# Causal masks of a 512-token attention: two bf16 matmuls per score block, or VectorE and GpSimd

### What is the reference?

```python
# x: 4 sequences of 512 tokens, 128 channels
x = x + 0.5 * ffn(layernorm(x))        # two layers of local attention and MLP (not touched)
x = x + attn(layernorm(x))             # the change acts here
x = x + 0.5 * ffn(layernorm(x))        # not touched

def attn(x, W_attn, b_attn, W_proj, b_proj):      # 16 heads of 8 channels
    q, k, v = jnp.split(x @ W_attn.T + b_attn, 3, axis=-1)
    q, k, v = to_heads(q), to_heads(k), to_heads(v)
    q, k = q * f, k * f
    att = jnp.einsum('bhqd,bhkd->bhqk', q, k) * (1.0 / math.sqrt(HD))
    att = jnp.where(causal, att, jnp.finfo(att.dtype).min)      # tril of 512 x 512
    att = jax.nn.softmax(att, axis=-1)
    y = jnp.einsum('bhqk,bhkd->bhqd', att, v)
    return y.transpose(0, 2, 1, 3).reshape(Bs, Ts, Cs) @ W_proj.T + b_proj
```

### What was edited?

The second matmul goes from both products. VectorE's reduction of a piece becomes one fused instruction that adds a mask (384 columns of zeros and the triangular block, bf16, aligned at the right) and takes the maximum, one for each head and query tile; it writes the masked scores back to PSUM. In the second product nothing is masked ahead of the exponential; GpSimd then sets the exponentials of later keys to zero in the diagonal blocks, in four instructions for each pair, and the value product waits for GpSimd instead of ScalarE. GpSimd's other work in the stage (parts of the split of q and k) is put between those calls.

```diff
@@ -43,6 +43,7 @@
 HO = [0, 114, 228]
 NH, HD = 16, DIM // 16
 BIG = -1e30
+LOWEST = -3e38
 ARENA = 27216
 TWO_ONES = float(np.array([0x3F803F80], np.uint32).view(np.float32)[0])
 
@@ -50,8 +51,8 @@
 
 C_ID, C_CEN, C_ONE, C_F = 0, 128, 256, 384
 C_KEPT = C_F + 2 * SEQ
-C_MF, C_MS, C_CS, C_CT = (C_KEPT + 128 * i for i in range(4))
-C_COS = C_KEPT + 512
+C_MF, C_MS, C_CS = (C_KEPT + 128 * i for i in range(3))
+C_COS = C_KEPT + 384
 C_SIN = C_COS + 2 * SEQ // 2
 C_ALL = C_SIN + 2 * SEQ // 2
 
@@ -82,7 +83,6 @@
     c[:, C_MF:C_MF + 128] = np.where(np.concatenate([start, second]), 0, BIG)
 
     c[:, C_CS:C_CS + 128] = np.where(i[None, :] <= i[:, None], 0, BIG)
-    c[:, C_CT:C_CT + 128] = np.where(i[None, :] >= i[:, None], 0, BIG)
 
     half = np.arange(0, DH, 2, dtype=np.float32)
     inv = (np.float32(1.0) / np.float32(10000.0) ** (half / np.float32(DH))).astype(np.float32)
@@ -135,8 +135,9 @@
 
         C = sb("C", [128, C_KEPT])
         ident, centre, mean = C[:, 0:128], C[:, 128:256], C[:, 256:384]
-        cb = sb("cb", [128, 5, 128], BF)
-        identb, mask_start, mask_inner, mask_qk, mask_kq = (cb[:, i, :] for i in range(5))
+        cb = sb("cb", [128, 3, 128], BF)
+        identb, mask_start, mask_inner = (cb[:, i, :] for i in range(3))
+        causal = sb("causal", [128, SEQ], BF)
         cc = sb("cc", [128, 2])
         xT = sb("xT", [128, BATCH, SEQ])
         yT = sb("yT", [128, BATCH, SEQ + 2])
@@ -332,6 +333,7 @@
         m_m4 = sem("m_m4")
         m_st = sem("m_st")
         m_exp = sem("m_exp")
+        m_causal = sem("m_causal")
         m_pv = sem("m_pv")
         m_osb = sem("m_osb")
         m_ot = sem("m_ot")
@@ -764,7 +766,7 @@
                     tr(bank[0:16, 0:128], mx[:, g, :], ident).then_inc(m_t, 1)
                 if what == "pv":
 
-                    pe.wait_ge(m_exp, 6 * (n + 1))
+                    pe.wait_ge(m_causal, 2 * (n + 1))
                     pe.wait_ge(m_vp, b + 1)
                     for kt in range(TILES):
                         for j in range(4):
@@ -797,9 +799,8 @@
                 for col, h, qt in s_units(n)[i]:
                     w = 128 * (qt + 1)
                     o = PS[:, 5 + u % 2, col:col + w]
-                    mm(o, qstb[k][0:72, h, 128 * qt:128 * qt + 128], kstb[k][0:72, h, 0:w],
-                       start=True, stop=False)
-                    last = mm(o[:, w - 128:w], identb, mask_qk, start=False, stop=True)
+                    last = mm(o, qstb[k][0:72, h, 128 * qt:128 * qt + 128], kstb[k][0:72, h, 0:w],
+                              start=True, stop=True)
                 last.then_inc(m_s, 1)
 
             def st_unit(n, i):
@@ -811,9 +812,8 @@
                     pe.wait_ge(m_exp, 3 * (n - 1) + i + 1)
                 for bank, col, h, kt in st_units(n)[i]:
                     w = SEQ - 128 * kt
-                    mm(PS[:, bank, col:col + w], kstb[k][0:75, h, 128 * kt:128 * kt + 128],
-                       qstb[k][0:75, h, 128 * kt:SEQ], start=True, stop=False)
-                    last = mm(PS[:, bank, col:col + 128], identb, mask_kq, start=False, stop=True)
+                    last = mm(PS[:, bank, col:col + w], kstb[k][0:75, h, 128 * kt:128 * kt + 128],
+                              qstb[k][0:75, h, 128 * kt:SEQ], start=True, stop=True)
                 last.then_inc(m_st, 1)
 
             def drain(block_no, j):
@@ -1330,8 +1330,9 @@
 
             def masks():
                 V.tensor_copy(cb[:, 0, :], ident)
-                V.tensor_copy(cb[:, 1:5, :], CS[:, 0:512].rearrange("p (i n) -> p i n", i=4)).then_inc(
-                    masks_done, 1)
+                V.tensor_copy(cb[:, 1:3, :], CS[:, 0:256].rearrange("p (i n) -> p i n", i=2))
+                V.memset(causal[:, 0:SEQ - 128], 0.0)
+                V.tensor_copy(causal[:, SEQ - 128:SEQ], CS[:, 256:384]).then_inc(masks_done, 1)
 
             def weights():
                 dve.wait_ge(w_ps, 1)
@@ -1463,15 +1464,11 @@
                 dve.wait_ge(m_s, u + 1)
                 if i == 0 and n >= 8:
                     dve.wait_ge(m_t, n // 2 - 3)
-                if i in (0, 2):
-                    o = c + 4 * (i // 2) + 3
-                    last = V.reduce_max(m[:, o:o + 1], bank, AX)
-                elif i in (1, 3):
-                    o = c + 4 * (i // 2)
-                    V.reduce_max(m[:, o + 2:o + 3], bank[:, 0:384], AX)
-                    last = V.reduce_max(m[:, o:o + 1], bank[:, 384:512], AX)
-                else:
-                    last = V.reduce_max(m[:, c + 1:c + 6:4], bank.rearrange("p (a n) -> p a n", a=2), AX)
+                for col, h, qt in s_units(n)[i]:
+                    w, o = 128 * (qt + 1), c + 4 * (h % 2) + qt
+                    scores = bank[:, col:col + w]
+                    last = V.tensor_tensor_reduce(scores, scores, causal[:, SEQ - w:SEQ], 1.0, LOWEST, ALU.add,
+                                                  ALU.max, m[:, o:o + 1])
                 last.then_inc(m_max, 1)
 
             def drain(block_no, j):
@@ -1633,19 +1630,39 @@
             zero_layers()
             layers(0)
 
-            def parts(b):
+            def first_rest(b):
 
                 pool.wait_ge(m_p1, b + 1)
                 P.tensor_tensor(qkf, qkf, partb[:, 0, :, :], ALU.subtract).then_inc(m_r1, 1)
+
+            def second_rest(b):
                 pool.wait_ge(m_p2, b + 1)
                 P.tensor_tensor(partb[:, 2, :, :], qkf, partb[:, 1, :, :], ALU.subtract).then_inc(m_p3, 1)
 
-            parts(0)
+            def drop_later_keys(n):
+
+                k = 2 * (n % 3)
+                pool.wait_ge(m_exp, 3 * (n + 1))
+                for row in range(k, k + 2):
+                    own = pe_s[:, row, 896:1024]
+                    P.affine_select(own, own, [[1, 128]], ALU.is_ge, 0.0, base=0, channel_multiplier=-1)
+                    first = pe_s[:, row, 0:128]
+                    own = bass.AP(first.tensor, first.offset, [list(first.ap[0]), [512, 3], [1, 128]])
+                    last = P.affine_select(own, own, [[0, 3], [1, 128]], ALU.is_ge, 0.0,
+                                           base=0, channel_multiplier=-1)
+                last.then_inc(m_causal, 1)
+
+            first_rest(0)
+            second_rest(0)
             pool.wait_ge(x_ready, 8)
             pool.wait_ge(m_p3, 1)
             set_slot(1)
-            for b in range(1, BATCH):
-                parts(b)
+            for r in range(LAG, ROUNDS):
+                if r in (4, 10, 18):
+                    first_rest(r // 8 + 1)
+                drop_later_keys(r - LAG)
+                if r in (4, 10, 18):
+                    second_rest(r // 8 + 1)
             pool.wait_ge(w_again, 16 * LAYERS)
             P.tensor_tensor(wq_low[:, :, :].bitcast(FR), wq_in, wqkv_s[:, :, :], ALU.subtract).then_inc(w_split, 1)
             pool.wait_ge(m_pv, 4 * BATCH)
```

### Where does the old version spend its time?

The page is one execution under the profiler, slowest core; times in us unless marked ns, Lnnn a source line. Parts: engine busy times, 40 slices in busy tenths (PEclk is TensorE's granted clock), DMA queues, the critical chain, the costliest instruction groups (busy, mean ns, idle before and its releaser), DMA issues. The chain is left out here.

```text
span 1105.6 us, 23922 instructions
## 1 busy us (share of the span) xinstructions
PE 970.3 (88%) x8487; PEld 667.3 (60%) x8487; DVE 814.5 (74%) x1365; ACT 675.4 (61%) x1839; POOL 435.6 (39%) x355
## 2 busy tenths in 40 slices
PE   6778999989999986789999997789999999999966
PEld 3666667676676745245656553676766767676652
DVE  4788879797787873476867754887877978788752
ACT  3457677767766754334655464577677667777742
POOL 3455456354554632210100004573645436364510
PEclk8789999999999998769989899899999999999996
DMA  7001000010100100211202010010101001000110
GB/s 220 21 20 29 20 19 19 20 30 21 30 19 19 28 9 16 81 44 46 71 19 88 3 59 10 20 25 17 27 20 28 20 20 31 19 19 20 28 34 15
DMA packets 30476, 36.06 MB, mean 33 GB/s; under 512 B 5527, under 2 KB 21191, under 8 KB 30407
## 3 DMA queue, kind: packets, MB, share of 16 engines
q1 hardware_dynamic: 28935, 34.62, 12.0%
q10 hardware_dynamic: 1152, 0.52, 0.2%
q0 software_dynamic: 320, 0.01, 0.0%
HBM read 7.68 MB, written 1.05 MB: 8 GB/s over the span
## 5 line engine op out<-in xcount | busy, mean ns | idle before, releaser
L998 ACT ACTIVATE arena<-PS,arena 128x128 f32<-128x128 f32 x512 | 180.3, 378 | 146.4 <-DVE arena L1252 146.4
L1564 POOL TENSOR_TENSOR arena<-arena,sinT 128x512 f32<-128x512 f32 x128 | 187.5, 1486 | 187.3 <-DVE arena L1209 187.3
L1583 POOL TENSOR_TENSOR arena<-arena 128x1024 f32<-128x1024 f32 x64 | 121.4, 1897 | 71.2 <-DVE arena L1260 71.2
L620 PEld LDWEIGHTS PS<-arena 128*64 128x64 f32 x1024 | 112.3, 139 | 44.5 <-issue 40.2
L620 PE MATMUL PS<-arena 128*64 128x128 f32 x1024 | 126.4, 277 | 13.8 <-DVE arena L1244 12.2
L622 PE MATMUL PS<-arena 128*64 128x128 f32 x1024 | 127.7, 279 | 0.0
L1577 POOL TENSOR_TENSOR arena<-arena 128x256 f32<-128x256 f32 x64 | 70.0, 1094 | 145.0 <-DVE arena L1223 141.5
L622 PEld LDWEIGHTS PS<-arena 128*64 128x64 f32 x1024 | 112.2, 139 | 0.0
L998 ACT ACTIVATION_READ_ACCUMULATOR arena<-PS,arena 128x1 f32 x512 | 111.1, 217 | 0.0
L597 PE MATMUL PS<-C,arena 128*128 128x128 f32 x512 | 70.4, 282 | 37.2 <-POOL arena L1577 29.1
L578 PE MATMUL PS<-wqkv_s,h_in 128*128 128x512 f32 x192 | 90.0, 469 | 11.8 <-DVE h_in L1191 8.1
(11 more groups left out here) (154 smaller groups left out, 2169.9 us busy)
## 6 DMA issues: line engine op xcount, KB each, us to landing
arena<-arena SPq DMA_DIRECT2D x128, 128.0 KB, 2.3
arena<-nsq SPq DMA_DIRECT2D x72, 128.0 KB
arena<-in_L_ffn_wqkv_dram SPq DMA_DIRECT2D x4, 768.0 KB, 5.8
out_dram<-arena SPq DMA_DIRECT2D x4, 256.0 KB, 2.3
arena<-constants_dram SPq DMA_DIRECT2D x1, 768.0 KB, 6.8
arena<-arena SPq DMA_DIRECT2D x48, 4.0 KB, 1.7
w_s<-in_L_ffn_w_dram SPq DMA_DIRECT2D x1, 682.0 KB, 8.1
arena<-in_L_attn_x_dram ACTq DMA_DIRECT2D x8, 64.0 KB, 3.5
```

The source lines that it names most:

```text
L620: mm(o[0:64].rearrange("p (a c) -> p a c", a=2), qz[:, h, 0:64], split, start=False, stop=h % 4 == 3)
L998: last = A(p_s[:, k, h, :], sc_ps[:, h * 128:(h + 1) * 128], ACT.Exp, bias=nmax[:, k, h:h + 1], accum_out=den[:, k, h:h + 1])
L1564: last = P.tensor_tensor(rs[:, 512 * c:512 * c + 512].rearrange("p (h a d) -> p h a d", h=HEADS, a=2), swapped, sinT[:, L % 2, j, c, :].re ...
L1583: P.tensor_tensor(p_s[:, k, :, :], p_s[:, k, :, :], rden[:, k, :].rearrange("p (h o) -> p h o", o=1).broadcast_to((128, HEADS, 128)), ALU. ...
```

### What were the times without the change?

| what | value |
|---|---|
| measured, median (lowest to highest) | 1103.16 us (1101.59 to 1109.63) |
| the profiled execution's own time, its span | 1108.2 us, 1105.6 us |
| TensorE busy | 970.3 us (88%) |
| VectorE busy | 814.5 us (74%) |
| ScalarE busy | 675.4 us (61%) |
| GpSimd busy | 435.6 us (39%) |
| mean granted clock of TensorE | 0.943 |
| maxima over 512 keys (L1468): first and last start | 460.1 us, 650.4 us |

### What did the forecast say?

TensorE was taken as the bound in the attention's quick stretches, passing to VectorE after the change. Rounds of about 5.6 instead of 6.0 us, 32 x 0.4 = 13 us, gave 1090 us, range 1071 to 1111.

### What happened to the run time?

New time over old: 1.0075, so slower.

With the change the kernel took 1116.12 us (median of 16 runs, 1110.99 to 1121.48), and the kernel before, measured again beside it, 1108.66 us (16 runs): a ratio of 1.0075, 95% interval 1.0049 to 1.0100. It became slower by three quarters of a per cent. The profiled execution has a span of 1117.9 us at a mean granted clock of 0.935.

What follows compares the result with a forecast made beforehand.

Steps and rivals of the forecast that it cites:

- They delay the product with the values only a little: 512-token attention: GpSimd's four selections, on a nearly idle engine, hold the value products up only a little; no size given.
- GpSimd's price: 512-token attention: four selections, priced from 292 ns for 128 elements, cost GpSimd roughly 2 us a round.
- At most 30 us: 512-token attention: dropping 16 mask matmuls a round saves TensorE about 0.9 us at full clock, at most 30 us in all.
- VectorE's price: 512-token attention: eight fused masked maxima take 4.4 us a round against 3.7 for seven reductions, 0.7 us more.
- Nearly all from the stretches at the lower clock: 512-token attention, 32 rounds: the 13 us gain comes nearly all from stretches where the granted clock is lower.
- the other side: Attention rounds: maxima a third dearer, or 4 us selections plus lower TensorE clock; 0.6 us more a round, 1122 us; over 1% slower 0.17.

### Why was the prediction wrong?

The prediction was 1090 us, in a range of 1071 to 1111, by rounds of 5.6 instead of 6.0 us, 13 us less than the 1103 us known then. The kernel became 0.75% slower (1116.12 against 1108.66 us). Below, the rounds are the stretch of the 512-token attention from the first row maximum to the last, and the tail is what follows, to the end of its last normalisation.

**The main cause of the loss: GpSimd's selections in the tail of the stage.** The rounds with scores came out even (191.7 us before, 192.3 after). Behind them, with no more scores to fill TensorE, the last two products of the exponentials with the values (value products) stand directly behind the selections, and the tail went from 22.0 to 28.4 us. With TensorE's masks put back for the last four pairs of heads alone, everything else as changed, the tail was 21.9 us and the kernel took 0.9999 of the time before (0.9982 to 1.0016) instead of 1.0075. With GpSimd's selections but plain maxima, the tail was 26.6 us.

**"They delay the product with the values only a little": this step failed.** GpSimd's price was right: "roughly 2 us a round" was forecast and 1.6 us measured (2 x 292 + 2 x 520 ns). The slack was read from the middle of the stage, where TensorE has the scores of later pairs to go on with, and was taken for the whole. In the tail there are none. Of its 6.4 us, 2.6 are longer gaps between the three value products, and 1.7 are the last product, which took 4.05 instead of 2.36 us after TensorE had stood idle for 3.48 us instead of 1.61. In the three kernels with selections on the last pairs, that product took 4.05 or 4.06 us behind such a gap; in those without, 2.36. The other 2.1 us are the first product, 4.50 instead of 2.36 us at a granted clock of 0.50. They are not shown to come from the selections: those were done 0.24 us before it started, and the clock had fallen just before, where TensorE had waited 0.79 us for the last of the fused maxima.

**"At most 30 us" of TensorE from the masks: mis-sized as a gain.** The forecast counted 0.9 us of TensorE less a round at full clock and twice that at half. At full clock that is 28 us for the 32 rounds, so by its own doubling 30 was no upper bound; and how the 0.4 us a round that it took as gain follow from 0.9 less and VectorE's 0.7 more, it does not say. Without any mask on TensorE and with plain maxima over unmasked scores, so without VectorE's price, the rounds got only 9.6 us shorter (182.1 us), or 0.30 us each. TensorE's busy time fell by 22.6 us there (179.6 to 157.0), and 13.0 of them came back as idle time: its waits for maxima rose from 7.3 to 13.5 us, as the two score banks let it run only two units ahead. At 99% busy in one good stretch of 20 us TensorE was taken for the bound; over all rounds it was busy for 179.6 of 191.7 us, and much of what was taken from it had VectorE right behind.

**VectorE's price was about right, and what it costs was not.** Forecast: 0.7 us more a round. Measured: VectorE is busy 17.2 us more over the rounds than with plain maxima (151.6 against 134.3), 0.54 us a round, and 3.3 of these 17.2 us are not the maxima but an operation that lay beside a GpSimd one (the last section). The rounds are 10.2 us longer with the fused maxima than with plain ones, and 7.1 us where both kernels have the tail mended (189.4 against 182.3). That eats most or all of the 9.6 us, where the forecast left 13 us over. The reading is that dear maxima and cheap products can't be set off against each other in busy time, since each engine already waited for the other in part.

**"Nearly all from the stretches at the lower clock": it went the other way.** The mean clock in the rounds went from 0.88 to 0.84, so on the whole more of them ran at the lower level, not less. That gaps of TensorE lower its clock and eat the gain fits the tail, where in all three kernels with selections on the last pairs the last product is slow behind some 3.5 us of idle time. But the length of the gap does not decide alone: behind 1.5 us the middle product took 2.36 us in two of these kernels and 4.05 in the third. For the rounds it stays open how much: between the changed kernel and the one with plain maxima, the same matmuls kept TensorE busy 6.6 us longer (clock 0.84 against 0.86) and it idled 3.6 us more; in the pair with the tail mended it is 1.5 and 5.6 us, with clocks of 0.86 and 0.85. The sums are 10.2 and 7.1 us. The rounds of the two kernels with fused maxima, the same code but for the last half microsecond, took 192.3 and 189.4 us, so one profile of each leaves some 3 us open, and neither the split nor the sum is finer than that.

**What was named as the other side was near.** The forecast's way to a slower kernel joined selections that hold the value products with a lower clock, but at twice the selections' price and in all rounds, at 1122 us. What happened is that chain at the forecast price, in the tail only.

The profiles leave some 5 us outside the stage (the span grew by 12.3 us, the stage by 7.0). It is not the moved addresses: the kernel before with the changed layout took 0.9978 (0.9948 to 1.0008). The medians differ by 7.5 us, which the stage accounts for; the rest of the one profiled execution was not traced to a cause.

### What carries over to other kernels?

Look at the last rounds of a pipelined stage by themselves: work that another engine does in the shadow of later rounds stands in the open there, and it can cost more than the steady rounds win; masking only the last four of 32 pairs in the old way brought all of it back here. With plain maxima over unmasked scores besides, so that nothing dear landed on VectorE, the kernel took 0.9936 of the time before (0.9910 to 0.9963): the change's idea was worth 0.6%, once both prices were gone. Where two engines are at 94 and 72% over a stage and tied by two buffers, work taken from the busier one is not worth its busy time: here 22.6 us of it gave 9.6. And what is moved has to be cheaper where it lands than the time that it frees, not than the time that it was busy.

### What did the runs show of the hardware that was not expected?

A VectorE operation on 16 x 128 elements, 280 ns in the kernel before, took 2.15 us where GpSimd was in a subtraction over 1024 columns. In the timeline of the changed kernel:

```profile
527.59 2.15 POOL L1636 TENSOR_TENSOR rstd<-rstd,nsq 128x1024 f32<-128x1024 f32 x1
...
527.73 2.15 DVE L1441 TENSOR_TENSOR arena<-arena 16x128 bf16<-16x128 f32 x1
```

VectorE's operation ends 0.14 us after GpSimd's, as if it had stood still for it; both read two tensors from SBUF. The Trainium skill's page "GPSIMD Engine Reference", section "Key points", says that GpSimd shares its SBUF interfaces with VectorE and that there is contention with VectorE instructions that have two SBUF inputs. This trace agrees, with 2.15 us against 0.28. Two of the 16 operations of this line took that long in the changed kernel, so their mean is 512 ns, and 280 ns with the fused maxima alone. The fused maxima read one tensor from PSUM and one from SBUF, and took the same time whether GpSimd selected (704 ns for 512 keys) or not (702 ns, with the fused maxima alone).
